# Four graph layers on one core: equal-ended edges out of the gathers, the second gcn pass in another order and two tiles' products moved into the next tile's visits

## The diff under test

Edges whose two ends are equal (all the self loops) leave the gathers. VectorE ranks them, GpSimd scatters all edges in 416 indirect transfers to a new list, the others to the front (`RC` = 392 chunks), the equal-ended ones to the back (25 chunks), and loads it again. For the equal-ended ones TensorE counts in hop1, by node and relation, how many there are (`c_self`), and VectorE adds each tile's own rows times these counts, eight operations a tile, in hop2 and rel1. Windows, one-hots and gathers use the new list. A check that every edge is in its window is added. In gcn2 the product runs one step later and ahead of the next turn, and relu and scaling of the next table go from VectorE to ScalarE. In rel1 the products of tiles 22 and 23 run ahead of the second-last group of chunks of the tile that follows.

```diff
+    OTHERS = E - N
+    RC = -(-OTHERS // (P * QUAD)) * QUAD
...
+    EARLY = (TILES - 2, TILES - 1)
...
# gpsimd, ahead of the relation layers
+            def move_near():
...
+                for c in range(CHUNKS):
+                    pool.indirect_dma_start(near_dram, bass.IndirectOffsetOnAxis(ap=idx_rel[:, c:c + 1], axis=0),
+                                            edges[:, c, :], None).then_inc(s_sorted, 16)
+                pool.wait_ge(s_sorted, 16 * CHUNKS)
+                pool.wait_ge(permuted, TILES)
+                pool.dma_start(work[:, 0:RT * 4], near_dram[0:RT * P].rearrange("(p c) f -> p (c f)", p=P)
+                               ).then_inc(s_srt, 16)
+                for row, parts in ((near_first, FIRST_RUNS), (near_end, END_RUNS)):
+                    for a, b, value in parts:
+                        nc.gpsimd.memset(row[:, a:b], value).then_inc(s_const, 1)
...
-                for c in range(CHUNKS):
-                    slot = c % GRING
+                    for c in range(chunks):
+                        slot = (pi * chunks + c) % GRING
...
+                gathers(RC)
# tensor
+            def count_own(t, b):
+                if t == 6:
...
+                    for to in range(TILES):
+                        for k in range(2):
+                            if to + k < RS:
+                                mm = pe.matmul(own_counts[:, to * REL:(to + 1) * REL], own_hot[k][:, to + k, :],
+                                               own_type[:, to + k, :], start=to == 0 and k == 0, stop=True,
+                                               skip_group_check=True)
...
-                     "gcn2": [(1, lambda t, b: turn("gcn2", halves[0:1], t)),
-                              (1, lambda t, b: rows_product("gcn2", t, [w2_sb[:]]))],
-                     "hop1": [],
+                     "gcn2": [(2, lambda t, b: rows_product("gcn2", t, [w2_sb[:]])),
+                              (1, lambda t, b: turn("gcn2", halves[0:1], t))],
+                     "hop1": [(1, count_own)],
...
+                        if n == "rel1" and t in EARLY and k == len(hot_parts(t)) - 2:
+                            for _, part in parts[n]:
+                                part(t - 1, (t - 1) % 2)
# scalar
+            def gcn2_table(t, b):
+                n = "gcn2"
+                root(n, t)
+                act.wait_ge(s_rstd, 2 * (len(NORMED) + t + 1))
+                nc.scalar.activation(ht(t), xt(t), ACT.Relu, scale=small[:, 0, 3:4], bias=small[:, 0, 4:5]
+                                     ).then_inc(s_scaled, 1)
+                act.wait_ge(s_scaled, TILES + t + 1)
+                nc.scalar.activation(table("hop1", t), ht(t), ACT.Copy, scale=dinv[:, t, 1:2]
+                                     ).then_inc(S[n, "table_ready"], 1)
# vector
+            def own_passed():
...
+                prep(nc.vector.tensor_tensor_scan(passed_own, mixed, mixed, 0.0, ALU.add, ALU.max))
...
+            def check_near():
+                dve.wait_ge(s_srt, 16)
+                dve.wait_ge(s_const, 14 + len(FIRST_RUNS) + len(END_RUNS) + 2)
...
+            placing = (own_passed, new_places, new_rows)
...
+                if i < len(placing):
+                    placing[i]()
+                if i == 2 * TILES - 1:
+                    check_near()
...
-                norm_rows(n, step, t, xt(t), ht(t))
-                step(nc.vector.tensor_scalar(table("hop1", t), ht(t), d(t, 1), None, ALU.mult))
-                dve.sem_inc(S[n, "table_ready"], 1)
+                dve.wait_ge(S[n, "std_ready"], t + 1)
...
+                nc.vector.reciprocal(small[:, 0, 3:4], small[:, 0, 2:3]).then_inc(s_rstd, 1)
...
+            def own_rows(n, t):
...
+                for r in range(REL):
+                    if r == 0 and n == "hop2":
+                        step(nc.vector.tensor_scalar(to, rows[:, r, :], c_self[:, t, r:r + 1], None, ALU.mult))
+                    else:
+                        step(nc.vector.scalar_tensor_tensor(to, rows[:, r, :], c_self[:, t, r:r + 1], to,
+                                                            ALU.mult, ALU.add))
...
-            static_tiles(None, [(2, gcn2_product), (1, gcn2_rows)],
-                         [(1, gcn2_rows), (2, gcn2_product), (1, gcn2_product)])
-            static_tiles(None, [(1, hop1_rows)])
+            static_tiles(None, [(1, gcn2_rows), (3, gcn2_product)])
+            static_tiles(None, [(1, hop1_rows), (1, own_onehots)])
...
+            static_tiles(None, [(1, hop2_rows), (5, own1), (4, rel), (2, hop2_product)],
...
+                static_tiles(tile_onehots("rel1"),
+                             [(1, lambda t, b: rel1_rows(t, b, own=True)), (3, own2),
+                              (2, lambda t, b: relations("rel1", t))],
...
```

More of the change, by code:

```diff
@@ L107, in evicted_by, with near_window, spread, tiles_at @@
         return (1, at // 3 + 1) if at % 3 == 2 else (0, at // 3 * 2 + at % 3 + 1)
-    HOT_WIDE, HOT_RING = QUAD, 12
+    OTHERS = E - N
+    RC = -(-OTHERS // (P * QUAD)) * QUAD
+    RQ = RC // QUAD
+    RS = TILES
+    RT = RC + RS
+    HOT_WIDE, HOT_RING = QUAD, 12
+    def near_window(t):
+        def spread(k):
+            part = min(1.0, k * P / N)
+            return MARGIN * math.sqrt(OTHERS * part * (1.0 - part))
+        first, last = OTHERS * t * P / N - spread(t), OTHERS * min(N, (t + 1) * P) / N + spread(t + 1)
+        hi = RC if t == TILES - 1 else min(RC, (int(last) // P + 2) // 2 * 2)
+        return max(0, int(first) // P // 2 * 2), hi
     def hot_parts(t):
-        lo, hi = window(t)
+        lo, hi = near_window(t)
         return [(a, min(a + HOT_WIDE, hi)) for a in range(lo, hi, HOT_WIDE)]
     HOT_FIRST = [sum(len(hot_parts(t % TILES)) for t in range(k)) for k in range(2 * TILES + 1)]
+    EARLY = (TILES - 2, TILES - 1)
     def last_tile(quad):
-        return max(t for t in range(TILES) if window(t)[0] < (quad + 1) * QUAD and window(t)[1] > quad * QUAD)
+        return max(t for t in range(TILES)
+                   if near_window(t)[0] < (quad + 1) * QUAD and near_window(t)[1] > quad * QUAD)
+    def tiles_at(c):
+        return [t for t in range(TILES) if near_window(t)[0] <= c < near_window(t)[1]]
+    def runs(of):
+        values = [float(P * of(tiles_at(c))) for c in range(RC)]
+        starts = [c for c in range(RC) if c == 0 or values[c] != values[c - 1]]
+        return [(a, b, values[a]) for a, b in zip(starts, starts[1:] + [RC])]
+    FIRST_RUNS, END_RUNS = runs(min), runs(lambda tiles: max(tiles) + 1)
+    PAD_PARTS = ((0, RT - RT // 2), (RT - RT // 2, RT))
+    PADS = RT - RT // 2
     DENSE = ["gcn1", "gcn2", "hop1", "hop2"]
@@ L139, in build_gnn @@
         sorted_dram = dram("edges_sorted", (CHUNKS * P, 4))
+        near_dram = dram("edges_near", (RT * P + CHUNKS + 1, 4))
         w_dram = dram("weights_dense", (NPAD, NPAD))
@@ L153, in build_gnn @@
         fields = sb("fields", [P, CHUNKS, FIELDS], BF16)
-        slot_hot = sb("slot_hot", [P, P, WIDE], BF16)
-        bucket_hot = sb("bucket_hot", [P, WIDE, BCK], BF16)
+        work = sb("work", [P, (P + BCK) * WIDE // 2])
+        slot_hot = work[:, 0:P * WIDE // 2].bitcast(BF16).rearrange("p (d c) -> p d c", c=WIDE)
+        bucket_hot = work[:, P * WIDE // 2:].bitcast(BF16).rearrange("p (c s) -> p c s", s=BCK)
+        near = work[:, 0:RT * 4].rearrange("p (c f) -> p c f", f=4)
         iota1 = sb("iota1", [P, P])
@@ L209, in build_gnn @@
         LANE = TILES * P
+        pads = t_sb[:, 5264:5264 + PADS * 4]
+        passed_own, rank, number_e, mixed = (t_sb[:, 3072 + k * CHUNKS:3072 + (k + 1) * CHUNKS] for k in range(4))
+        own_b = t_sb[:, 2848:2848 + CHUNKS // 2].bitcast(BF16)
+        spare = y_sb[:, 1:, :].rearrange("p r d -> p (r d)")
+        near_first, near_end, near_in, near_under = (spare[:, k * RT:(k + 1) * RT] for k in range(4))
+        own_hot = [gathered[:, TILES * D:TILES * D + RS * P // 2].bitcast(BF16).rearrange("p (c d) -> p c d", d=P),
+                   y_sb[:].rearrange("p r d -> p (r d)")[:, 0:RS * P // 2].bitcast(BF16).rearrange(
+                       "p (c d) -> p c d", d=P)]
+        c_self = recs[:].rearrange("p k f s -> p (k f s)")[:, 0:TILES * REL].rearrange("p (t r) -> p t r", r=REL)
+        own_at = [post2n[:, k * 32:k * 32 + RS] for k in range(2)]
+        own_type = post2n[:, 64:64 + RS * REL // 2].bitcast(BF16).rearrange("p (c r) -> p c r", r=REL)
         rel_hot = stream[:].rearrange("p k d -> p (k d)")[:, 0:HOT_RING * HOT_WIDE * P].rearrange(
@@ L260, in build_gnn @@
         ends_ps = prod[:, 0:TILES]
+        own_before = turn_ps[:].rearrange("p k d -> p (k d)")[:, 0:CHUNKS]
+        own_total = prod[:, 0:CHUNKS]
+        own_counts = y_ps[1][:].rearrange("p a b -> p (a b)")[:, 0:TILES * REL]
         DEG = D + 1
@@ L474, in irregular @@
         def irregular(eng):
-            return eng.value_load(flag[0:1, 0:1], min_val=0, max_val=2 * CHUNKS * P)
```

(174 more changed lines are left out.)

4 lines of the change are left out of this document (2 added, 2 removed).

## The computation

```python
def _rgcn_layer(x, W, b, src, dst, edge_type, num_nodes):
    xt = jnp.einsum('ni,rio->rno', x, W)                 # 8 tables of rows
    msg = jax.nn.relu(xt[edge_type, src] + b)
    return jax.ops.segment_sum(msg, dst, num_segments=num_nodes)

def reference(x, src, dst, edge_type_8, edge_weight, ...):
    h = jnp.maximum(_layernorm(x, axis=-1), 0.0)
    x = x + _L0_gnn_ref(h, ...)    # sage: weighted sum of neighbours, two products
    ...
    x = x + _L1_gnn_ref(h, ...)    # gcn1, gcn2: normalised sums and products
    ...
    x = x + _L2_gnn_ref(h, ...)    # hop1, hop2: two weighted hops, then a product
    ...
    x = x + _L3_gnn_ref(h, ...)    # rel1, rel2: two calls of _rgcn_layer
```

## The kernel as it stood

| what | us |
|---|---|
| median of 3 runs | 2936.07 |
| the profiled execution's own time | 2936.83 |
| its span in the profile | 2935.0 |
| TensorE busy | 2529.4 (86%) |
| VectorE busy | 1276.3 (43%) |
| GpSimd busy | 821.9 (28%) |
| ScalarE busy | 556.1 (19%) |

### Its profile

The page is one execution under the profiler, slowest core; times in us unless marked ns, Lnnn a source line. Parts: engine busy times, 40 slices in busy tenths (PEclk is TensorE's granted clock), DMA queues, the critical chain, the costliest instruction groups (busy, mean ns, idle before and its releaser), DMA issues.

```text
span 2935.0 us, 33591 instructions
## 1 busy us (share of the span) xinstructions
PE 2529.4 (86%) x12757; PEld 1920.2 (65%) x12758; DVE 1276.3 (43%) x2758; ACT 556.1 (19%) x1692; POOL 821.9 (28%) x867
## 2 busy tenths in 40 slices
PE   6699999999889889999999999589998875666666
PEld 4488888888755458888777776456666544545544
DVE  7778888877456651111333334233333221222221
ACT  1155555555400000000111112011111110000000
POOL 2000000000000000000000000777777747777776
PEclk9799999999989999999999999789999988888988
DMA  2022222222256434444444443445454443333333
GB/s 75 1 102 96 91 102 89 98 87 101 84 184 219 135 124 148 156 151 152 133 136 134 146 138 116 134 149 159 145 157 149 148 131 110 111 108 113 109 110 98
DMA packets 144214, 361.50 MB, mean 123 GB/s; under 512 B 21409, under 2 KB 85007, under 8 KB 144043
## 3 DMA queue, kind: packets, MB, share of 16 engines
q1 hardware_dynamic: 45940, 194.06, 19.0%
q0 software_dynamic: 39936, 109.11, 13.0%
q10 hardware_dynamic: 58166, 56.07, 5.6%
HBM read 242.08 MB, written 117.07 MB: 122 GB/s over the span
## 4 chain that ended last, share of the span: by engine, by line
PE 51%; POOL 23%; DVE 12%; issue 10%; ACT 2%; DMA 1%; DVEq 0%; PEld 0%; PEldq 0%; SPq 0%; POOLq 0%; ACTq 0%
POOL gathered L668 23%; PE agg L942 22%; PE y L762 8%; PE agg L842 6%; PE y L803 4%; PE prod L755 3%; PE agg L1021 2%; DVE gathered L1457 1%; ACT gathered L1125 1%; DMA gathered<-table_rel,idx_rel 1%; PE agg L831 1%; PE turn_ps L740 1%; PE y L806 1%; DVE y_sb L1424 1%; DVE slot_hot L1434 1%
## 5 line engine op out<-in xcount | busy, mean ns | idle before, releaser
L668 POOL DMA_INDIRECT gathered<-table_rel,idx_rel x832 | 802.7, 965 | 2090.1 <-DMA table_rel<-t_sb 1837.2
L1021 PE MATMUL agg<-gathered,stream 128*128 128x256 f32 x2400 | 630.2, 421 | 256.3 <-DMA gathered<-table_rel,idx_rel 225.5
L1021 PEld LDWEIGHTS agg<-gathered,stream 128*128 128x128 f32 x2400 | 491.8, 210 | 400.0 <-issue 212.5
L942 PE MATMUL agg<-t_sb,stream 128*128 128x256 f32 (+1 forms) x1875 | 379.4, 364 | 8.3 <-DMA stream<-counts_dense 8.3
L942 PE MATMUL agg<-gathered,stream 128*128 128x256 f32 (+1 forms) x1875 | 379.4, 361 | 0.1
L942 PEld LDWEIGHTS agg<-t_sb,stream 128*128 128x128 f32 (+1 forms) x1875 | 300.7, 160 | 82.9 <-issue 10.3
L942 PEld LDWEIGHTS agg<-gathered,stream 128*128 128x128 f32 (+1 forms) x1875 | 298.6, 159 | 73.3 <-issue 0.4
L842 PE MATMUL agg<-h_sb,stream 128*128 128x257 f32 x1250 | 336.2, 393 | 0.0
L1066 ACT COPY turned<-turn_ps 128x256 f32<-128x256 f32 (+2 forms) x100 | 40.3, 403 | 1217.1 <-PE turn_ps L740 1217.1
L803 PE MATMUL y<-gathered,relw 128*128 128x128 f32 x1300 | 238.0, 292 | 24.4 <-ACT t_sb L1142 17.8
L803 PEld LDWEIGHTS y<-gathered,relw 128*128 128x128 f32 x1300 | 220.2, 193 | 50.6 <-ACT t_sb L1142 23.4
(11 more groups left out here) (186 smaller groups left out, 1971.6 us busy)
## 6 DMA issues: line engine op xcount, KB each, us to landing
table_rel<-y_sb ACTq DMA_DIRECT2D x176, 256.0 KB, 3.2
stream<-weights_dense SPq DMA_DIRECT2D x50, 832.0 KB, 4.5
stream<-counts_dense SPq DMA_DIRECT2D x50, 800.0 KB, 4.4
stream<-weights_dense SPq DMA_DIRECT2D x50, 768.0 KB, 4.3
weights_dense<-stream SPq DMA_DIRECT2D x25, 832.0 KB, 3.4
weights_dense<-stream SPq DMA_DIRECT2D x25, 768.0 KB, 3.2
gathered<-table_rel,idx_rel POOLq DMA_INDIRECT x832, 2.8
counts_dense<-t_sb SPq DMA_DIRECT2D x25, 416.0 KB, 4.0
```

Of the source, the lines that this page charges most:

```text
L668: pool.indirect_dma_start(gathered[:, slot * D:(slot + 1) * D], None, tables[n], bass.IndirectOffsetOnAxis(ap=idx_rel[:, c:c + 1], axis=0) ...
L942: mm = pe.matmul(sums(n, t)[:, 0:width], of[:, s * P:(s + 1) * P], table(n, s), start=s == 0, stop=n in ("hop1", "hop2") and s == TILES - ...
L1021: mm = pe.matmul(agg[t % 2][:, 0:D], rel_hot[:, hot % HOT_RING, c - first, :], gathered[:, slot * D:(slot + 1) * D], start=c == lo, stop=c ...
```

## Forecast, written ahead of the run

The prediction took both relation layers to be bound by POOL's issue of gathers. Gains of 61, 10 and 23 us less 17 us of costs made 77 us, giving 2859 us, between 2836 and 2900.

## Measured

Change in run time: +1.6%.

The changed kernel takes 2983.22 us (median of 7 runs, 2977.57 to 2986.81) against 2936.19 us before on the same chip: a ratio of 1.0156, 95% interval 1.0145 to 1.0168. It is 47 us slower. The prediction was 2859 us, between 2836 and 2900; the other side that it named was 2990 us.

The account below looks back on a forecast made before the run.

Parts of the forecast that it names:

- the pace of the scatters: First stage: 416 new scatters through POOL at 1.26 us need 522 us, with about 600 us there for them.
- The rival: First stage: scatters at 1.75 us beside busy VectorE make the check end it 130 us late; 2990 us; slower, chance 0.10.
- 2 x 24 gathers fewer: Both relation layers: 392 chunks instead of 416 each, at 1.26 us a gather, 61 us less if TensorE keeps pace.
- the rearranged gcn2: Second gcn pass: new lags break the loop of waits, and three wide VectorE operations a tile become two ScalarE ones; 23 us gained.
- two early products: End of the first relation layer: two of three tiles' products run while gathers still come; 10 us gained.
- VectorE's added operations: First stage: about 18 more VectorE operations of some 0.5 us, often on the chain, cost 9 us.
- hop1 loses 5 us: In hop1, counting own edges adds some 50 small matmuls, costing 5 us.
- the own-edge sums: 400 new VectorE operations of 0.42 us, falling where VectorE is mostly idle, cost 3 us at the stage ends.

## Review

### Why the prediction was wrong

**The main cause.** The change scatters all edges to a new list in 416 indirect transfers that GpSimd issues during the first stage, and VectorE checks the list at that stage's end. The kernel lost 47 us because the scatters took 1.71 us each instead of 1.26, so that VectorE, and behind it TensorE and ScalarE, stood 111.9 us for the last of them. With the check alone moved to a later stage the kernel took 2874.16 us, 0.977 of the time before; in that run the check of the windows no longer has a say in which path is taken.

**The step that failed** is the pace of the scatters: "about 600 us are there for them, and at 1.26 us they need 522". The sum put their wait at nothing. The 600 us were right: the scatters start at 178 us, VectorE comes to its check at 785 us, and landing and loading the list take 7 us. The 1.26 us were taken from the gathers of the relation layers, where VectorE does little. In the first stage it was busy 474 of 610 us, 304 of them in four products and compares with two tensors in SBUF, and GpSimd's issue stands while such an operation runs: a scatter took 0.96 us beside an idle VectorE, 4.14 us beside products of mostly 3.4 or 3.7 us, 1.80 us beside compares of about 1.8 us. In rel2 of the kernel before, with such operations added there, gathers stretched in the same way, to 3.44 and 1.55 us on average. The kernel before held the sign: beside its one-hots of the relation layers, which also have two SBUF inputs and last 0.72 us, the gathers of rel1 took 1.06 us on average and up to 1.46, and beside additions of the same length with one input from PSUM 0.95 us. First six such one-hots in a row, then an addition, in its timeline:

```profile
1869.41 3.79 DVE L1767 SCALAR_TENSOR_TENSOR stream<-iota,tilebase,edges 128x512 f32<-128x512 f32 x6 [0.25 <-DVE post L1713]
1869.59 1.38 POOL L668 DMA_INDIRECT gathered<-table_rel,idx_rel  x1 [0.30 <-issue]
...
1892.63 0.69 DVE L1371 TENSOR_TENSOR y_sb<-y,relb_sb 128x512 f32<-128x512 f32 x1 [2.02 <-PE y L762]
1892.67 0.95 POOL L668 DMA_INDIRECT gathered<-table_rel,idx_rel  x1 [0.31 <-issue]
```

**The rival was the outcome.** The prediction named this mechanism as the way to the other side, with 1.75 us a scatter, a wait of 130 us and 2990 us; 1.71, 111.9 and 2983 were measured. It got one chance in ten. That the two times lie so near is in part chance: the wait came out 18 us shorter than named, and the gains elsewhere 15 us smaller than forecast. The wait has a sharp edge: up to 1.44 us a scatter (600 us over 416) it costs nothing, above it each tenth of a microsecond costs 42 us. On a pace borrowed from another stage a margin of 15% deserved more than that chance.

The Trainium skill's page "SBUF — State Buffer", section "Who interferes with whom", says that VectorE and GpSimd share a pair of SBUF ports, and that a VectorE instruction with two SBUF inputs contends with a GpSimd instruction that reads SBUF, while one with at most one SBUF input outside the two-port modes does not. The runs agree: gathers, whose indices lie in SBUF, took 3.44 us on average beside products of two SBUF tensors of 3.55 us, and 0.95 us beside operations with one input from PSUM. The section counts `tensor_scalar` among the operations that can enter a two-port mode, and beside one of 0.96 us from SBUF to SBUF gathers took 1.68 us. It also reports that an earlier probe did not see `tensor_tensor` stall a DMA, and infers the reason; for the indirect transfers here `tensor_tensor` did hold up the issue, and the measurement decides.

**The other terms**, point by point. That 2 x 24 gathers fewer bring 61 us: the mechanism held, the stretches of both layers shrank by 22.8 and 27.4 us, 50 in all. The rest went into gathers that became slower, 979 ns on average instead of 965: 14 ns times 784 is 11 us. The own-edge sums, one more VectorE operation with two SBUF inputs, explain 5 us of it (92 gathers beside them took about 1.00 us); beside the one-hots gathers took 1.09 us in the two layers instead of 1.04, and why is open. That the rearranged gcn2 brings 23 us: 29.8 us; TensorE's idle time there fell from 23 to 4 us. That two early products bring 10 us at the end of rel1: the stretch grew by 4.2 us; with the products put back it was another 4.4 us longer, so the move helped, and what else was added there, by the waits VectorE's own-edge sums, cost about twice as much; that they are all of it was not tried. That VectorE's added operations cost the first stage 9 us: at most 4.4 us, by the run with the check moved. That hop1 loses 5 us: 0.6 us. That the own-edge sums, at 0.42 us each, cost 3 us at the stage ends: they took 0.49 us, and the end of hop2 alone grew by 8.6 us, where TensorE now waits 4.0 us for VectorE and an own-edge sum 4.0 us for ScalarE. Without the wait these terms sum to -62 us, where -77 was forecast; the run with the check moved measured -68, against 2942 us for the kernel before on the chip of that run.

### What to carry to other kernels

Work put on an idle engine is free only if it ends before somebody waits for it; price its pace in the stage where it will run, beside the engines that are busy there, and ask how far the pace may slip before the wait opens. The indirect transfers that GpSimd issues here are such a case: beside VectorE operations with two SBUF inputs of 1.8 us and more, one came through per operation. If the result is needed only later, wait for it later: here moving one check turned a loss of 47 us into a gain of 68, though with the check no longer choosing the path.

### What the runs showed of the hardware

The issue of an indirect transfer by GpSimd, 0.95 us and a gap of 0.30 alone, is held up by some VectorE operations until they end: beside back-to-back operations with two SBUF inputs one issue came through per operation, every 3.57 us beside operations of 3.55 us and every 1.79 us beside operations of 1.76 us. A VectorE operation with one f32 input in SBUF and its output in SBUF (1536 elements in 0.96 us) did the same, every 2.0 us, two operations long; one with an input from PSUM did not (0.95 us). VectorE lost nothing in return: the 1536-wide compares of the first stage took 1.75 us with the scatters and without. And the scatters' 16-byte writes hardly slowed the first stage: with them in it, and nobody waiting, it ended 4.4 us later, 2.8 of which were there before the first scatter.
